# Two attentions in one list of 32 groups, with the stage between them beside it

## What was changed

The steps of both attentions, of the stage between them and of the routing come from one list, `PLAN.steps`, that a list scheduler (`Plan`) writes when the kernel is built. It keeps a model clock for every engine, with costs in ns, and at each turn takes the candidate that would leave TensorE idle least, then the one of lowest rank. The candidates are the next maximum, score, values step, small transposition, or step of the chain of side work. All loops over batches are unrolled. Further:

- The stage between the attentions is a chain of steps per batch that begins when the last group of the batch in the first attention is done. It uses a second form of norm (`again`): the rows are scaled once more by ScalarE (`rescale`), and the gain and bias are applied as ScalarE copies the transposed tile (`h_in`). The rotation works in place, in four steps.
- The sums are transposed (`flip`), inverted as 128x16, copied wide by GpSimd (`widen`), and transposed back (`spread`), where VectorE scales the attended values from PSUM.
- The queries of four heads of the second attention lie in one tile `q_all`; the keys of each head lie in a tile of their own with zeros at the rows of the other heads (`load2`). The contraction has 104 rows in the place of 98.
- The probabilities have buffers for three quads of scores in the place of two; the rings of stacks have three places in the place of four; keys and values of the first attention, and values of the second, are read where they were made.

```diff
+ROWS2 = STACK + 2 * GROUP
+V_ROW = HEADS * (HD2 + 1)
+RING = 3
+PROBS = 3
+QUADS = 12
+FIRST2 = BATCH * GROUPS
+ALL = 2 * FIRST2
+LOADS1 = 3 * GROUP
+LOADS2 = 3 + 3 * GROUP
...
+def middle_steps():
+
+    steps = [("project", 0), ("project", 1)]
+    steps += norm_pieces(0) + [("norm", ("x1", 0, 0))] + norm_pieces(1)
+    steps += [("again", j) for j in range(5 + 3 * NEWTON)] + [("rescale", 0)]
+    steps += [("h", half) for half in range(CHUNKS)] + [("qkv", n) for n in range(SB)]
+    steps += [("turning", j) for j in range(4)] + [("rotate", j) for j in range(4)]
+    return steps + [("qk", w) for w in range(2)]
+
+
+FREE = [("project", 1), ("post", ("project", 1)), ("h", 1), ("qk", 1)] + [("qkv", n) for n in range(1, SB)]
...
+class Plan:
+
+
+
+    PE_LAT, STRIP_LAT, WAKE = 210, 230, 100
+    SMALL = 210
...
+    def add(self, kind, g, what, **numbers):
+        self.steps.append(Step(kind, g, what, **numbers))
+
+    def on_pe(self, cost, ready, strips=False):
+        begin = max(self.pe, ready + self.WAKE if ready else 0)
+        if strips != self.strips:
+            cost += 95 if strips else 70
+            self.strips = strips
+        self.pe = begin + cost
+        return self.pe + (self.STRIP_LAT if strips else self.PE_LAT)
...
+    def on_tile(self, kind, g, what, pe_cost, dve_cost, ready, late=60):
+        slot = self.tiles % 2
+        arrive = self.on_pe(pe_cost, max(ready, self.tile_free[slot])) + 100
+        self.aside(arrive)
+        self.add(kind, g, what, tile=self.tiles)
+        self.tiles += 1
+        self.dve = max(self.dve, arrive) + dve_cost
+        self.tile_free[slot] = self.dve + late
+        return self.dve
...
+    def middle(self, b):
+        return middle_steps() + ([("zero", j) for j in range(4)] if b == BATCH - 1 else [])
+
...
+        self.add("load", g, None)
+        self.sp = max(self.sp, at) + LOADS2 * 430
+        self.loaded[g] = self.sp + 2500
...
+        elif kind == "flip":
+            self.flipped = done = self.on_tile("flip", g, what, 440, 250, ready)
+            self.flips += 1
+            self.add("widen", g, what)
+            self.pool = max(self.pool, done + 190) + 1200
+            self.special.append((self.pool + 60, "spread", g, what))
+        elif kind == "spread":
+            done = self.on_tile("spread", g, what, 440, 640, ready)
+            if g % GROUPS == GROUPS - 1 and what == 1:
+                self.follow(g // GROUPS, self.middle(g // GROUPS), done + 60)
+        elif kind == "turn":
+            self.flipped = done = self.on_tile("turn", g, what, 440, 900, ready)
...
+    def choices(self):
+        tile = self.tile_free[self.tiles % 2]
+        score_g = self.score // (GROUP * QUADS)
+        found = []
+        g = self.item // len(self.items)
+        if g < ALL and g <= score_g + 1 and g in self.loaded:
+            found.append((max(tile, self.loaded[g]), 0 if self.dve < self.pe + 1200 else 2.5, "max", 0))
+        n = self.score // GROUP
+        if score_g < ALL and score_g in self.rows_in and (n < PROBS or n - PROBS in self.used):
+            ready = self.bank_free[self.bank()]
+            if self.score % (GROUP * QUADS) == 0:
+                ready = max(ready, self.rows_in[score_g])
+            found.append((ready, 1 if self.act < self.pe + 1200 else 2.2, "score", 0))
+        if self.value * GROUP + GROUP <= self.score:
+            g, q = divmod(self.value, QUADS)
+            c, kb, _ = QUAD_LIST[q]
+            ready = self.exps[self.value]
+            held = g % GROUPS == 0 and 0 < g < FIRST2 and q == CB - 1 and ("project", g // GROUPS - 1, 1) not in self.passed
+            if kb == 0:
+                while self.drains and self.may_drain():
+                    self.drain()
+                held = bool(self.drains)
+                ready = max(ready, self.chunk_at)
+            if not held:
+                found.append((ready, 2, "values", 0))
...
+            found.append((max(ready, tile), 1.5, "special", k))
+        if self.chain and self.chain[0][0] in ("TILE", "UNIT"):
+            free = tile if self.chain[0][0] == "TILE" else self.bank_free[self.bank()]
+            self.offer = (self.chain_at, "chain", 0, None)
+            found.append((max(self.chain_at, free), 1.7 - max(0, self.pe - self.since) / 2500, "chain", 0))
+        return found
...
+            def order(choice):
+                ready, rank, _, _ = choice
+                return max(0, max(self.pe, ready + self.WAKE) - self.pe - 100), rank
+
+            ready, _, what, k = min(found, key=order)
...
+        stack = sb("stack", [P, RING, GROUP, SEQ], F32R, both)
+        probs = sb("probs", [P, PROBS * GROUP, BANK], F32, both)
...
+        q_all = sb("q_all", [P, RING, SEQ], F32R, both)
...
+            def load2(g):
+                r, b, first = g % RING, (g - FIRST2) // GROUPS, GROUP * (g % GROUPS)
+                sp.wait_ge(quad_done, QUADS * (g - RING + 1))
+                sp.wait_ge(qk_stored, 16 * 4 * (b + 1))
+                if g < FIRST2 + RING:
+                    sp.wait_ge(cleared, GROUP * (g - FIRST2 + 1))
+                    for h in range(GROUP):
+                        sp.dma_start(stack[STACK + h:ROWS2:GROUP, r, h, :].bitcast(F32).rearrange("p (n q) -> p n q", q=P),
+                                     ones[0:2, :].unsqueeze(1).broadcast_to([2, SB, P])).then_inc(ones_in[r], 16)
+                for part in range(3):
+                    rows = slice(LATENT * part, LATENT * (part + 1))
+                    sp.dma_start(q_all[rows, r, :].bitcast(F32),
+                                 q_dram[b, part % 2, first:first + GROUP].rearrange("h c q -> (h c) q")).then_inc(stack_in[r], 16)
+                    for h in range(GROUP):
+                        own = slice(LATENT * part + HD2 * h, LATENT * part + HD2 * (h + 1))
+                        sp.dma_start(stack[own, r, h, :].bitcast(F32), k_dram[b, part // 2, first + h]).then_inc(stack_in[r], 16)
...
+            def h_in(s):
+
+                act.wait_ge(scores_ready, s.unit + 1)
+                if s.g and s.what == 0:
+                    act.wait_ge(qk_stored, 16 * 4 * s.g)
+                act.activation(h_t[:, BANK * s.what:BANK * (s.what + 1)], score_ps[:, s.bank, :], ACT.Identity,
+                               bias=gain1[:, 1:2], scale=gain1[:, 0:1]).then_inc(probs_ready, 1)
...
+            def rescale(b):
+
+                act.wait_ge(rescale_ready, b + 1)
+                act.wait_ge(x1_stored, 16 * b + 16)
+                for n in range(SB * b, SB * (b + 1)):
+                    last = act.activation(x[:, n, :], xn[:, n, :], ACT.Copy, scale=rstd[:, n - SB * b:n - SB * b + 1])
+                last.then_inc(h_ready, 1)
...
+            def keys_of(g, h, rows, columns):
+
+                if g < FIRST2:
+                    at = SEQ * (g // GROUPS)
+                    return latent[0:min(rows, ROWS1), at + columns.start:at + columns.stop]
+                return stack[0:rows, g % RING, h, columns]
+
+            def queries_of(g, h, rows, columns):
+
+                if g < FIRST2:
+                    return stack[0:min(rows, ROWS1), g % RING, h, columns]
+                return q_all[0:rows, g % RING, columns]
...
+            def flip(s):
+
+                pe.wait_ge(chunk_free, CHUNKS * s.g + s.what + 1)
+                tile = tile_at(s)
+                for m in range(CB):
+                    last = pe.transpose(tile[:, P * m:P * (m + 1)], sum_inv[:, P * m:P * (m + 1)], ident[:])
+                last.then_inc(tile_ready, 1)
+
+            def spread(s):
+
+                pe.wait_ge(widened, CHUNKS * s.g + s.what + 1)
+                tile = tile_at(s)
+                for m in range(CB):
+                    last = pe.transpose(tile[:, P * m:P * (m + 1)], wide_inv[:, m].rearrange("p h c -> p (h c)"), ident[:])
+                last.then_inc(tile_ready, 1)
...
-                def inverse(c, m):
-                    part = sum_inv[:, P * m:P * (m + 1)]
-                    if m == 0:
-                        dve.wait_ge(a.chunk_free, chunk_free.next())
-                    ins = dve.reciprocal(part, part)
-                    if m == CB - 1:
-                        ins.then_inc(a.inverted, 1)
-
-                def scale(g, c):
-                    dve.wait_ge(a.inverted, inverted.next())
-                    part = attended[:, g, BANK * c:BANK * (c + 1)]
-                    dve.tensor_tensor(part, part, sum_inv[:], ALU.mult).then_inc(a.inverse_ready, 1)
...
+            def flip(s):
+                tile = tile_at(s)[:, 0:BANK].rearrange("p (m h v) -> p m h v", m=CB, h=GROUP)
+                dve.reciprocal(turn_inv[:], tile[:, :, :, 0:1]).then_inc(tile_done, 1)
+
+            def spread(s):
+                tile = tile_at(s)
+                part = attended[:, s.g % GROUPS, BANK * s.what:BANK * (s.what + 1)]
+                dve.tensor_tensor(part, tile[:, 0:BANK], part, ALU.mult).then_inc(tile_done, 1)
```

(149 more changed lines are left out.)

1501 lines of the change are left out of this document (717 added, 784 removed).

## The program it belongs to

```python
def attention1(x):                    # x is layer-normed, [4, 1024, 128]
    q = einsum('bld,dhk->blhk', x, Wq)              # 16 heads of 64
    latent = einsum('bld,dc->blc', x, Wkv_down)     # 32 columns
    k = einsum('blc,chk->blhk', latent, Wk_up)
    v = einsum('blc,chk->blhk', latent, Wv_up)
    s = einsum('bqhd,bkhd->bhqk', q, k) / 8         # causal mask, softmax
    return einsum('bqhd,hdo->bqo', einsum('bhqk,bkhd->bqhd', softmax(s), v), Wout)

def block2(x):                        # x is layer-normed
    h = layernorm(x) * ln1_g + ln1_b
    q, k, v = split((h @ Wqkv).reshape(4, 1024, 16, 24))   # 16 heads of 8
    q, k = rope(q), rope(k)                         # causal mask, softmax
    x = x + attention(q, k, v) @ Wproj
    h2 = layernorm(x) * ln2_g + ln2_b
    gates = softmax(h2 @ Wgate); experts = top_k(gates, 2)  # 8 experts, capacity 1024
    return x + sum(gate * (gelu(h2 @ W1[e] + b1[e]) @ W2[e] + b2[e]))

x = x + layernorm(attention1(layernorm(x)))
out = x + layernorm(block2(layernorm(x)))
```

## Where the time went without the edit

| what | value |
|---|---|
| median of 3 runs | 2092.62 us (2091.64 to 2104.7) |
| profiled execution | 2094.36 us, span of its instructions 2092.6 us |
| TensorE matmul busy | 1635.0 us, 78% of the span |
| VectorE busy | 1317.8 us, 63% |
| ScalarE busy | 843.9 us, 40% |
| GpSimd busy | 362.5 us, 17% |
| granted TensorE clock | 0.876 of full speed |

### Its profile

How to read it: one execution, slowest core, us unless ns; L and a number is a source line. 1 busy time by engine, 2 the same in 40 slices (tenths; PEclk the granted TensorE clock), 3 DMA queues, 4 the chain that set the end, 5 groups by cost and what they waited for, 6 DMA issues and landing times. The chain is left out here.

```text
span 2092.6 us, 30883 instructions
## 1 busy us (share of the span) xinstructions
PE 1635.0 (78%) x9553; PEld 886.3 (42%) x9553; DVE 1317.8 (63%) x3699; ACT 843.9 (40%) x1813; POOL 362.5 (17%) x415
## 2 busy tenths in 40 slices
PE   5889999998999999974438888887788888727950
PEld 3444444444444444332214454443445444325840
DVE  4666667787687867729537676675667677032327
ACT  1144453554345535431203554454445445403322
POOL 1001110110011101115220110014012201422541
PEclk8589999999999999996657998898889999658985
DMA  4111220222022201000252443224023220002432
GB/s 101 49 42 42 48 54 25 59 58 51 12 54 55 57 24 40 2 5 10 81 125 30 113 80 65 25 29 60 11 28 40 37 25 1 24 16 71 130 93 70
DMA packets 90089, 101.55 MB, mean 49 GB/s; under 512 B 28834, under 2 KB 73009, under 8 KB 89408
## 3 DMA queue, kind: packets, MB, share of 16 engines
q1 hardware_dynamic: 85824, 94.18, 21.4%
q0 software_dynamic: 4096, 5.30, 1.0%
HBM read 36.05 MB, written 29.43 MB: 31 GB/s over the span
## 5 line engine op out<-in xcount | busy, mean ns | idle before, releaser
L820 ACT ACTIVATE probs<-score_ps 128x512 f32<-128x512 f32 (+3 forms) x1536 | 700.1, 491 | 874.8 <-PE score_ps L997 845.3
L1375 DVE CUSTOM_DVE_ANT_0 tile_ps<-tile_ps,late_key 128x128 f32<-128x128 f32 (+7 forms) x1024 | 758.2, 775 | 341.2 <-PE tile_ps L983 334.9
L997 PE MATMUL score_ps<-q_stack,k_stack 98*128 98x512 f32 (+2 forms) x1536 | 552.9, 407 | 46.5 <-ACT probs L820 35.4
L983 PE MATMUL tile_ps<-k_stack,q_stack 96*128 96x512 f32 (+2 forms) x1536 | 460.1, 394 | 105.3 <-DVE max_of L1375 63.6
L997 PEld LDWEIGHTS score_ps<-q_stack,k_stack 98*128 98x128 f32 x1536 | 279.8, 196 | 400.8 <-ACT probs L820 317.8
L524 POOL TENSOR_SCALAR_AFFINE_SELECT probs<-probs 128x512 f32<-128x512 f32 x256 | 164.5, 643 | 1442.1 <-ACT probs L820 1442.1
L983 PEld LDWEIGHTS tile_ps<-k_stack,q_stack 96*128 96x128 f32 x1536 | 273.0, 204 | 280.9 <-DVE max_of L1375 142.1
L1013 PE MATMUL value_ps<-probs,v_blocks 128*32 128x512 f32 (+3 forms) x3072 | 345.4, 523 | 20.7 <-POOL probs L524 20.4
L1020 PE MATMUL score_ps<-probs,ones 128*32 128x512 f32 (+3 forms) x1536 | 165.0, 502 | 0.0
L1375 DVE DVE_READ_ACCUMULATOR2_ANT max_of<- 128x1 f32 x1024 | 144.2, 141 | 0.0
L1395 DVE RECIPROCAL sum_inv<-sum_inv 128x128 f32<-128x128 f32 x128 | 120.1, 944 | 34.7 <-ACT sum_inv L765 34.7
(11 more groups left out here) (152 smaller groups left out, 1059.1 us busy)
## 6 DMA issues: line engine op xcount, KB each, us to landing
q_stack<-q_high SPq DMA_DIRECT2D x128, 128.0 KB
q_stack<-q_low SPq DMA_DIRECT2D x64, 128.0 KB
q_stack<-q_scratch SPq DMA_DIRECT2D x64, 128.0 KB
k_stack<-k_scratch SPq DMA_DIRECT2D x64, 128.0 KB
k_stack<-latent SPq DMA_DIRECT2D x16, 392.0 KB
expert_in<-slots_in SPq DMA_DIRECT2D x8, 516.0 KB, 6.1
slots_in<-q_stack SPq DMA_DIRECT2D x4, 1024.0 KB, 4.2
token_out<-q_stack SPq DMA_DIRECT2D x4, 1024.0 KB, 7.5
```

The costliest lines, as they stand in the source:

```text
L820: act.activation(probs[:, u % 8, off:], score_ps[:, u % a.score_banks, off:], ACT.Exp, scale=a.scale).then_inc(a.probs_ready, 1)
L983: last = pe.matmul(tile[:, col:col + wide], q_stack[0:STACK, r, h, P * qb:P * (qb + 1)], keys_of(r, h)[0:STACK, k0:k0 + wide], start=True, ...
L997: last = pe.matmul(score_ps[:, unit % a.score_banks, start:], keys_of(r, h)[:, P * kb:P * (kb + 1)], q_stack[0:ROWS, r, h, BANK * c + star ...
L1375: ins = dve.tensor_tensor_reduce(row, row, late_key[:, SEQ - keys:], 1.0, MASKED, ALU.add, ALU.max, max_of[:, h, qb:qb + 1])
```

## On the chip

New time over old: 0.8636, so faster.

The changed kernel takes 1812.05 us (median of 4 runs, 1807.7 to 1815.24); the kernel before took 2097.61 us beside it. The ratio is 0.8636, with a 95% interval of 0.8597 to 0.8675. The profiled execution took 1810.96 us, its span is 1809.2 us.

The account below looks back on a forecast made before the run. TensorE was taken to bound both attentions. From 2093 us: minus 101 (idle between them), 25 (clock there), 60 and 15 (second attention's idle and clock), plus 46 (transposes) gives 1938 us, range 1870 to 2010, 8 times in 10.

Parts of the forecast that it names:

- The stage between the attentions: Between the attentions: beside attention work, TensorE's 101 us of idle time nearly all go and its 79 us shrink by some 25.
- The first attention has 6% to give and I count nothing: First attention: TensorE, busy 187.72 of 200 us, bounds it, so no gain was counted there.
- 46 us for 256 added transposes: TensorE's added work: 128 transposes cost 23.2 us, so 256 more were counted as 46 us of added kernel time.
- only protects the gain: VectorE loses 120.1 us of reciprocals, making room for norms and rotations; as TensorE bounds, no time of its own was counted.
- 75 us for the second attention: Second attention: third probability buffer and model-timed list close 60 of about 140 us idle, plus 15 us for the clock.
- The end was counted as unchanged: After the attentions: the last batch's routing, the experts and the output stay as they are, no gain counted.
- The slow side: Both attentions: badly fitting fixed list makes in-order engines wait, first attention grows about 150 us, time near 2160; slower by over 1%: 0.06.

## Review

### Why the prediction was wrong

The forecast was 1938 us with a range of 1870 to 2010; the kernel took 1812 us. The direction was right, and the fall in the span was 283 us where 155 were forecast. The main cause of the measured outcome has two halves. The stage between the attentions now runs beside them: with that stage put apart again, the changed kernel took 1953.7 us in place of 1812.1, so the overlap is worth 142 us. The other 143 us come almost wholly from denser attentions, measured in that same kernel. Each attention has 16 groups of four heads, and the stretches are counted between the transposes of the groups' row maxima: from group 0 to group 15 it took 719 us where the kernel before needed 766, and from group 16 to group 31 it took 575 where the kernel before needed 665.

- **The stage between the attentions: right in mechanism, a little small.** The forecast took 101 us of TensorE's idle time and 25 us for the clock, 126 us together. Putting the stage apart again in the changed kernel cost 142. From the maxima of group 15 to those of group 16 it took 239.9 us with 114.8 us idle at a clock of 0.69, and takes 44.3 us with 1.4 us idle at a clock of 1.00; the work moved into the attentions gives part of that back.
- **"The first attention has 6% to give and I count nothing": the step that failed.** It read a TensorE that is busy 187.72 of 200 us as one with nothing left to give. Busy time held loss of its own. In the kernel before, a score matmul stood between the values and the sums of each quad (four scores with their values and sums), so TensorE went to the matmuls of 32 output columns 354 times from group 0 to group 15. The changed kernel keeps values and sums together and goes there 176 times. With values and sums put together in the kernel before, and nothing else changed, the time fell from 2096 to 2060 us, the first attention by 34.2 us and TensorE's busy time in it by 39.0, with the same matmuls. Giving back the third buffer of probabilities cost the changed kernel 18.8 us from group 0 to group 16, 11.3 of them busy time of a kind that was not traced further. With the stage apart, the first attention was 47.4 us shorter than before, with 35 us of new transposes in it; 21.5 of the 47.4 are idle time that went, 25.8 busy time.
- **46 us for 256 added transposes: a wrong term.** Their busy time is there, 35 us by their lines up to group 15, but not as time of the kernel. With the reciprocals back on VectorE and no such transposes, the changed kernel took 1831.8 us, 20 more than with them. From group 0 to group 16 TensorE lost only 8.8 us of busy time and gained 19.8 of idle time. Most of the new waiting is of scores for ScalarE's probabilities (17.1 to 33.5 us in the whole run), less of it for VectorE's maxima (9.2 to 14.4 us); how the load on VectorE, 92 us more from group 0 to group 16, leads to the former stays open. That TensorE bounds, and VectorE's relief "only protects the gain", was too simple.
- **75 us for the second attention (60 of idle time, 15 of clock): too small, and the clock was not it.** With the stage apart it gained 90.4 us; with the last batch's stage in it, 66.0. Its idle time fell from 111.0 to 35.5 us; the granted clock was 0.92 before and 0.93 after. Of the 66 us, two buffers in place of three give back 10.2, and VectorE's side steps in fixed places 18.0; the two may overlap. Some 38 us are left to TensorE's own order and to what else changed, such as the queries of four heads in one tile and the values, which are now matmuls of 9 output columns in the place of 32. No run separated these.
- **The end was counted as unchanged; it is 14.7 us shorter.** It was not looked into (8.1 us of it are TensorE's busy time), and spreads by about 4 us between profiles of nearly the same code.

By stretches the miss of 128 us in the span is: 93 in the first attention (46 added in the sum, 47.4 taken away on the chip), 15 in the second, 14 in the overlap (140.2 of span against 126), and the rest at start and end.

The slow side, a fixed list that stalls in-order engines, did not come: TensorE is idle 38.4 us in the first attention, after 51.6 in the kernel before. But the list does matter. Replacing only the scheduler's rule for VectorE's side steps by one step ahead of each maximum cost 40 us, and moving one kind of step by one place in the kernel before removed a wait of 24 us without any gain, as waits for VectorE and GpSimd grew by as much.

The Trainium skill, "Perfetto Trace Analysis", Identifying the Most-Contended Engine, holds that the matmul busy share is not a good measure of how close a kernel is to its bound, and names the busy share of weight loads beside it. Here the matmul share was 93% in the first attention before (714.59 of 766.22 us) while 34 us could be had by order alone. With values and sums together in that kernel the matmul share was 92% (675.60 of 732.00), and that of the weight loads went from 43% (330.22 of 766.22) to 47% (343.05 of 732.00); the runs agree.

### What to carry to other kernels

A TensorE row that reads nine tenths busy can still hold loss (here 34 of 766 us, by one change of order): look at the start times inside a period of the pattern, and count how often it changes between matmuls of 128 and of 32 output columns. A serial stage between two full ones is best priced by equal work, from a mark in the last group of one to the same mark in the first group of the other (here 240 us, with about one group's own work in it, which takes some 50 us elsewhere), since a window drawn round the hollow misses its edges. Work moved from an engine with room on average to the busiest one can still pay where another stage is about to join the first (here 20 us); and a single wait removed from a fixed pattern may only come back at the next step.

### What the runs showed of the hardware

- Changing between the matmuls of 128 and of 32 output columns costs TensorE time that the profile lists as busy. Halving the visits in the kernel before saved 34.2 us over 180 quads, 0.19 us for each visit spared, while TensorE's busy time fell by 39.0 us.
- A reciprocal of 128x128 fp32 took VectorE 944 ns, one of 128x16 took 250 ns, and the multiplication of a 128x512 tile 687 ns (means). Four of the first were dearer for this kernel, by 20 us in all, than two sets of four transposes, a small reciprocal, and a copy on GpSimd of 640 ns in the mean.
- Between the attentions of the kernel before, the mean granted clock was 0.67 over 180 us in which TensorE was busy for 79.18, and its work there ran slower: the projection of queries, keys and values took 32.3 us busy for 64 matmuls, against 27.6 us inside the attentions of the changed kernel, where the clock was 0.93 to 0.99.
